# A reordered first stage whose x1 goes out by an accumulating DMA, and a convolution that contracts 64 channels times two taps

**Profile.** One profiled execution on the slowest core, in us unless ns is written; L12 is line 12 of the kernel. 1 busy time (PEld: TensorE's weight loads), 2 busy tenths in 40 slices (PEclk: granted clock), 3 DMA queues, 4 the chain that ended last, 5 costly groups with the idle time before them and its releaser, 6 DMA issues.

```text
span 956.0 us, 19744 instructions
## 1 busy us (share of the span) xinstructions
PE 783.0 (82%) x6876; PEld 617.4 (65%) x6876; DVE 586.4 (61%) x1378; ACT 373.3 (39%) x712; POOL 428.5 (45%) x485
## 2 busy tenths in 40 slices
PE   5789897898989797956219998999999999999700
PEld 3556564565647474724208887999888998889700
DVE  6645556666665757564617686666775666756574
ACT  4242434435353445242105353333443333433342
POOL 2200246544545455565452534554444555444533
PEclk9999998999999999978559999999999999999955
DMA  7310132422222222225833345233453233232486
GB/s 228 112 35 1 50 103 97 156 63 72 83 72 77 78 66 68 62 73 191 318 78 110 57 124 140 44 50 49 122 141 56 44 50 50 46 50 50 81 242 116
DMA packets 76955, 88.65 MB, mean 93 GB/s; under 512 B 18328, under 2 KB 65704, under 8 KB 76784
## 3 DMA queue, kind: packets, MB, share of 16 engines
q1 hardware_dynamic: 52848, 50.87, 17.3%
q0 software_dynamic: 14880, 22.55, 13.5%
q10 hardware_dynamic: 9184, 14.68, 4.6%
HBM read 50.36 MB, written 37.72 MB: 92 GB/s over the span
## 4 chain that ended last, share of the span: by engine, by line
PE 62%; DVE 15%; DMA 6%; issue 5%; POOL 4%; ACT 3%; SPq 2%; DVEq 1%; ACTq 1%; POOLq 0%
PE bank L268 19%; PE bank L270 18%; PE bank L269 18%; DMA front_pool<-in_x 4%; DVE weight_pool L1059 2%; DVE newton_inner L835 2%; PE bank L1384 2%; POOL expert_lists L484 2%; PE bank L1519 1%; DMA weight_pool<-in_W2T 1%; PE bank L1374 1%; PE bank L1309 1%; DVE fin_st L1224 1%; SPq L327 1%; PE bank L1333 1%
## 5 line engine op out<-in xcount | busy, mean ns | idle before, releaser
L784 ACT ACTIVATE r_sb<-bank,b1c 128x256 f32<-128x256 f32 x288 | 119.4, 473 | 236.7 <-PE bank L270 232.3
L583 POOL DMA_INDIRECT moe_sum<-y_w,idcur x72 | 117.9, 1637 | 181.0 <-DVE y_w L1214 161.5
L1201 DVE CAST hnT<-r_sb 128x512 f16<-128x512 f32 x144 | 84.0, 583 | 60.4 <-ACT r_sb L784 55.0
L268 PE MATMUL bank<-xmT,weight_pool 128*128 128x256 f16 x400 | 109.8, 275 | 2.1 <-DVE xmT L1187 1.6
L269 PE MATMUL bank<-xmT,weight_pool 128*128 128x256 f16 x400 | 109.8, 274 | 0.0
L270 PE MATMUL bank<-xmT,weight_pool 128*128 128x256 f16 x400 | 109.8, 274 | 0.0
L268 PE MATMUL bank<-weight_pool,hnT 128*128 128x256 f16 x400 | 109.1, 273 | 0.5 <-DVE hnT L1203 0.5
L270 PE MATMUL bank<-weight_pool,hnT 128*128 128x256 f16 x400 | 109.0, 273 | 0.0
L269 PE MATMUL bank<-weight_pool,hnT 128*128 128x256 f16 x400 | 109.0, 273 | 0.0
L1203 DVE TENSOR_TENSOR hnT<-r_sb,hnT 128x512 f16<-128x512 f32 x144 | 103.3, 717 | 5.0
L268 PE MATMUL bank<-conv_w,hT 128*128 128x128 f16 x512 | 88.7, 220 | 7.0 <-DVE hT L883 7.0
(11 more groups left out here) (265 smaller groups left out, 2179.7 us busy)
## 6 DMA issues: line engine op xcount, KB each, us to landing
xm<-expert_lists SPq DMA_DIRECT2D x37, 256.0 KB, 3.0
front_pool<-in_x SPq DMA_DIRECT2D x16, 512.0 KB, 3.8
weight_pool<-in_W1T ACTq DMA_DIRECT2D x7, 1024.0 KB, 4.9
weight_pool<-in_W2T ACTq DMA_DIRECT2D x7, 1024.0 KB, 8.6
expert_lists<-filler SPq DMA_DIRECT2D x24, 264.0 KB, 2.9
out_x<-x1p SPq DMA_DIRECT2D x8, 512.0 KB, 3.4
moe_sum<-h2x SPq DMA_DIRECT2D x7, 512.0 KB, 2.9
rt_row<-modulation_rows SPq DMA_DIRECT2D x8, 384.0 KB, 4.4
```

The lines of the kernel that those rows point to most:

```text
L268: pe.matmul(ps, sh, mh, start=first, stop=False)
L583: pool.indirect_dma_start(out=moe_acc, out_offset=bass.IndirectOffsetOnAxis(ap=idcur[:, j:j + 1], axis=0), in_=y_w[:, j, :], in_offset=Non ...
L784: act.activation(hf[:, c, :], bank[c // 2][:, (c % 2) * T:(c % 2 + 1) * T], ACT.Relu, bias=b1c[:, e * KF + c:e * KF + c + 1], scale=1 / WS)\
L1201: dve.tensor_copy(hm[:, 0, 2 * q:2 * q + 2, :], pair).then_inc(S["hm_hi"], 1)
```

**Old kernel.**

| what | before |
|---|---|
| time, median of 3 | 956.41 us (956.26 to 960.74) |
| profiled execution, its own time | 957.88 us |
| its span | 956.0 us |
| TensorE matmul busy | 783.0 us (82%) |
| TensorE weight load busy | 617.4 us (65%) |
| VectorE busy | 586.4 us (61%) |
| ScalarE busy | 373.3 us (39%) |
| GpSimd busy | 428.5 us (45%) |
| chain that ended last | PE 62%, DVE 15%, DMA 6%, issue 5%, POOL 4%, ACT 3% |

**Task.**

```python
x = L0_attn_hidden_states                                  # (8, 512, 256)
mod = (_silu(L0_c) @ L0_wmod).reshape(8, 6, 1, -1)
sa, ca, ga, sb, cb, gb = (mod[:, n] for n in range(6))     # ga, gb kept at 0.25 or more in size
h = _layernorm(x) * (1 + ca) + sa
# the mixer
h, gate = split(h @ in_proj_w.T)                           # 512 and 512 channels
conv = grouped_conv(h, conv_w) + conv_b                    # 8 groups of 64 channels, 4 taps, causal
h = residual = conv * silu(gate)
hn = _layernorm(h) * ln_g + ln_b
h = silu(hn @ fc_w.T + fc_b) @ cproj_w.T + cproj_b + residual
x = x + ga * (h @ out_w.T)                                 # called x1 in the kernel
# the experts
h = _layernorm(x) * (1 + cb) + sb
top_w, top_i = softmax(top_2(h @ Wr.T + br))
o = relu(h @ W1.T + b1) @ W2.T + b2                        # of the 2 chosen of 8 experts, times top_w
x = x + gb * (_layernorm(h + o) * gamma + beta)
```

**Modification.**

- The convolution's weights are stored for 8 groups of 64 channels instead of 4 blocks of 128. One matmul contracts 64 channels of two taps at once, over 128 rows, and makes 64 columns. Its input `h_stacked` holds in one half of its rows a group's 64 channels and in the other half the same channels one token later; both halves are copied from `hT` by DMA, 16 copies of 64 rows in each round, issued by SyncE, with one semaphore for each block of 128 channels.
- The row of beta is written to the output ahead, and x1 is added to it by an accumulating DMA from GpSimd, instead of x1 + beta made by GpSimd and stored.
- The low half of xT is made by VectorE instead of GpSimd.
- The order of work in a round is changed on every engine: x of the next element is loaded ahead of xr, `proj_h` 2 comes ahead of the first transpose of hn, fc is parted by a convolution tile, `out_proj` uses banks 5, 0, 1, 5 in turn instead of 5 alone.
- The two weights of a token come from Tanh instead of Sigmoid.
- In the last part VectorE multiplies all eight elements by the gate row, instead of four by GpSimd, and eps is added as the bias of the Sqrt.

```diff
-        hT_all = sb("hT", [P, 2 * KI * (PAD + SEQ)], F16)
+        hT_all = sb("hT", [P, 2 * KI * SEQ], F16)
         hT = hT_all[:, :].rearrange("p (h k n) -> p h k n", h=2, k=KI)
+
+        assert G == P // 2 and TAPS == 4
+        hS_all = sb("h_stacked", [P, 2 * 2 * KI * (PAD + SEQ)], F16)
+        hS = hS_all[:, :].rearrange("p (h g n) -> p h g n", h=2, g=2 * KI)
...
+        OUT_BANK = (5, 0, 1, 5)
...
+                if front:
+                    sp.dma_start(block_rows(out_rows, i), beta_row(i)).then_inc(S["beta_stored"], 16)
+                if pre and not (isinstance(i, int) and i == 0):
+                    sp.wait_ge(S["xn_done"], i + 1)
+                    sp.dma_start(xa[:, :, :], rows_of(x_rows, i + 1)).then_inc(S["xa_loaded"], 16)
+                if front:
+                    for c in range(KI):
+                        sp.wait_ge(S["h_lo"], i * KI + c + 1)
+                        for g in range(2):
+                            for odd in range(2):
+                                rows = slice(((g + odd) % 2) * G, ((g + odd) % 2 + 1) * G)
+                                sp.dma_start(hS[rows, :, 2 * c + g, PAD - odd:PAD - odd + SEQ],
+                                             hT[g * G:(g + 1) * G, :, c, :]).then_inc(H_STACKED[c], 16)
                 if mid:
                     if not (isinstance(i, int) and i == 1):
                         sp.wait_ge(S["x1_done"], (i - 1) * SUB)
                     sp.dma_start(xr[:, :, :], rows_of(x_rows, i - 1)).then_inc(S["xr_loaded"], 16)
                     sp.dma_start(ga_row[:, :], mod_bc(i - 1, 0, 1)).then_inc(S["ga_loaded"], 16)
-                if pre and not (isinstance(i, int) and i == 0):
-                    sp.wait_ge(S["xn_done"], i + 1)
-                    sp.dma_start(xa[:, :, :], rows_of(x_rows, i + 1)).then_inc(S["xa_loaded"], 16)
...
-                    sp.wait_ge(S["x1p_done"], b * SUB + SUB)
-                    sp.dma_start(rows_of(out_rows, b), x1p[:, :, :]).then_inc(S["row_stored"], 16)
                     if not (isinstance(b, int) and b == NB - 1):
...
-            def xT_lo(b):
-                for k in range(KD):
-                    pool.wait_ge(S["xT_hi"], b * KD + k + 1)
-                    pool.tensor_tensor(xT[:, 1, k, :], xT_f[:, k, :], xT[:, 0, k, :], ALU.subtract)\
-                        .then_inc(S["xT_lo"], 1)
...
+
+                    wait_alone(pool, S["x1_done"], (b + 1) * SUB)
+                    wait_alone(pool, S["beta_stored"], (b + 1) * 16)
+                    pool.dma_start(rows_of(out_rows, b), x1[:, :, :], accum_op=ALU.add)\
+                        .then_inc(S["x1_stored"], 16)
...
-                    for j in range(SUB):
-                        pool.tensor_tensor(x1p[:, j, :], x1[:, j, :], rt_row[:, 2, :], ALU.add)\
-                            .then_inc(S["x1p_done"], 1)
...
-                if pre:
-                    xT_lo(i + 1)
...
+                    h_hi(i, 2)
                 if mid:
                     hnT_hi(i - 1, 0)
-                    hnT_hi(i - 1, 1)
-                if front:
-                    h_hi(i, 2)
-                if mid:
-                    hnT_hi(i - 1, 2)
                 if front:
                     h_hi(i, 3)
                 if mid:
-                    hnT_hi(i - 1, 3)
+                    for j in range(1, SUB):
+                        hnT_hi(i - 1, j)
+                if mid:
+                    silu_u(i - 1, 0)
                 if route:
                     b = i - 2
                     act.wait_ge(S["ln_ready"], b + 4)
...
-                if mid:
-                    b = i - 1
-                    for m in range(KD):
-                        act.wait_ge(S["u_ps"], b * KD + m + 1)
-                        if m == 0 and not (isinstance(b, int) and b == 0):
-                            act.wait_ge(S["s_lo"], b * KD)
-                        act.activation(s_f[:, m, :], bank[m][:, :], ACT.Silu, bias=fc_bias[:, m:m + 1],
-                                       scale=1 / WS).then_inc(S["s_f32"], 1)
-                        act.wait_ge(S["s_f32"], b * KD + m + 1)
-                        act.activation(sT[:, 0, m, :], s_f[:, m, :], ACT.Copy).then_inc(S["s_hi"], 1)
                 if isinstance(i, int) and i == 0:
                     mixer_weights_hi()
                 if front:
                     gate(i, 1)
+                if mid:
+                    silu_u(i - 1, 1)
+                if front:
+                    gate(i, 2)
+                if pre:
+                    xn_norm(i + 1)
                 if route:
                     for k in range(KD):
...
+                if front:
+                    gate(i, 3)
                 if pre:
-                    xn_norm(i + 1)
-                if front:
-                    gate(i, 2)
-                if front:
-                    gate(i, 3)
+                    xT_split(i + 1)
...
-                    act.activation(weights[:, 0, :], dlt[:, :], ACT.Sigmoid, scale=-1.0)
-                    act.activation(weights[:, 1, :], dlt[:, :], ACT.Sigmoid).then_inc(S["weights_done"], 1)
-                if pre:
-                    xT_split(i + 1)
+                    act.activation(weights[:, 0, :], dlt[:, :], ACT.Tanh, scale=-0.5)
+                    act.activation(weights[:, 1, :], dlt[:, :], ACT.Tanh, scale=0.5).then_inc(S["weights_done"], 1)
...
+            def xT_lo(b):
+                for k in range(KD):
+                    dve.wait_ge(S["xT_hi"], b * KD + k + 1)
+                    dve.tensor_tensor(xT[:, 1, k, :], xT_f[:, k, :], xT[:, 0, k, :], ALU.subtract)\
+                        .then_inc(S["xT_lo"], 1)
...
                 if front:
                     h_lo(i, 0)
                     h_lo(i, 1)
-                if mid:
-                    hnT_lo(i - 1, 0)
-                    hnT_lo(i - 1, 1)
                 if pre:
                     ln1_stats(i + 1)
                 if front:
                     h_lo(i, 2)
                 if mid:
-                    hnT_lo(i - 1, 2)
+                    hnT_lo(i - 1, 0)
                 if front:
                     h_lo(i, 3)
                 if mid:
-                    hnT_lo(i - 1, 3)
+                    for j in range(1, SUB):
+                        hnT_lo(i - 1, j)
                 if route:
                     ln2_stats(i - 2, 3)
                 ln12(i, pre, route)
                 if isinstance(i, int) and i == 0:
                     mixer_weights_lo()
+                if mid:
+                    s_lo(i - 1, 0)
                 if front:
                     r_tile(i, 0)
                 if mid:
-                    for m in range(KD):
-                        dve.wait_ge(S["s_hi"], (i - 1) * KD + m + 1)
-                        dve.tensor_tensor(sT[:, 1, m, :], s_f[:, m, :], sT[:, 0, m, :], ALU.subtract)\
-                            .then_inc(S["s_lo"], 1)
+                    s_lo(i - 1, 1)
...
+                if pre:
+                    xT_lo(i + 1)
...
-                        pe.wait_ge(S["s_f32"], (b - 2) * KD + m + 1)
+                        pe.wait_ge(S["t_done"], (b - 2) * SUB + m + 2)
...
                     if j == 0:
-                        pe.wait_ge(S["h_lo"], b * KI + c + 1)
-                    for t in range(TAPS):
-                        w = (c * TAPS + t) * P
-                        tt = slice(j * P + t, j * P + t + P)
-                        mm = three(pe, bank[3][:, c * P:(c + 1) * P], (hT[:, 0, c, tt], hT[:, 1, c, tt]),
-                                   (conv_w[:, 0, w:w + P], conv_w[:, 1, w:w + P]), False,
-                                   c == KI - 1 and t == TAPS - 1)
+                        pe.wait_ge(H_STACKED[c], (b + 1) * 64)
+                    for g in (2 * c, 2 * c + 1):
+                        for t in range(0, TAPS, 2):
+                            w = (g * TAPS + t) // 2 * G
+                            tt = slice(j * P + t, j * P + t + P)
+                            mm = three(pe, bank[3][:, g * G:(g + 1) * G], (hS[:, 0, g, tt], hS[:, 1, g, tt]),
+                                       (conv_w[:, 0, w:w + G], conv_w[:, 1, w:w + G]), False,
+                                       g == 2 * KI - 1 and t == TAPS - 2)
...
             def out_proj(b, j):
-                if not (isinstance(b, int) and b * SUB + j == 0):
-                    pe.wait_ge(S["t_done"], b * SUB + j)
                 if j == 0:
+                    if not (isinstance(b, int) and b == 0):
+                        pe.wait_ge(S["t_done"], b * SUB)
                     pe.wait_ge(S["s_lo"], (b + 1) * KD)
+                if j == 3:
+                    pe.wait_ge(S["t_done"], b * SUB + 1)
+                ps = bank[OUT_BANK[j]]
                 t = slice(j * P, (j + 1) * P)
                 for k in range(KI):
...
                     proj_h(i, 0)
                     proj_h(i, 1)
                     proj_gate(i, 0)
+                    proj_h(i, 2)
                 if mid:
                     turn_hn(i - 1, 0)
```

(80 more changed lines are left out.)

63 lines of the change are left out of this document (32 added, 31 removed).

**Predicted.** TensorE and the 7 us it stands idle in a 50.81 us round set the end. 956 us less 41 for narrower matmuls and 12 for idle time gave 903 us, range 886 to 926.

**Outcome.** Change in run time: +3.9%.

The kernel became slower: 995.96 us (median of 4 runs, 990.24 to 999.06) against 958.11 us (4 runs, 956.26 to 960.74), a ratio of 1.039 with a 95% interval of 1.035 to 1.043.

What follows compares the result with a forecast made beforehand.

Steps and rivals of the forecast that it cites:

- the sixteen copies of a round: First stage, each round: about 0.4 us each for SyncE to issue, a few us to land; no wait counted.
- the new order: First-stage rounds: 1 to 2 us of TensorE's 7 us idle come back per round, 12 us in eight rounds.
- the narrower matmuls: Convolution: 64 columns cost about 28 ns instead of 55, saving 5.2 us a round, 41 us over eight, on TensorE's path.
- the forecast's own cover for them: First-stage rounds: turns, a gate product and fc stand ahead of the need for the copies, so no wait is counted.
- VectorE no longer waits 2.8 us for x: First-stage round: the load of x, queued behind the previous round's x1, is issued first, so VectorE's 2.8 us wait shrinks.
- the xT subtraction: First-stage round: moves from GpSimd to VectorE, about 1.5 us.
- The end: Last part: VectorE gates what GpSimd did, 1 us either way.
- The way to the other side: Convolution: late copies make each first tile wait over 7 us in eight rounds, about 963 us; slower given 0.03.

**Why the prediction was wrong.**

The forecast was 903 us, within 886 to 926; the kernel took 995.96 us. Two steps failed. The forecast counted no wait for the sixteen copies of a round; they cost 51.3 us, which is the main cause. And it counted 1 to 2 us a round won by the new order, 12 us in all; the order cost 28.7 us. Both figures are of the first part, up to the start of the last r tile (the VectorE instruction that multiplies a convolution tile by its gate), which came at 404.3 us before and at 448.1 us after, in one profiled execution of each kernel. The 43.8 us between are 28.7 by the order with its other parts, 36.2 less by the narrower matmuls, and 51.3 by the copies.

- **The narrower matmuls: right, but for the set-up.** The forecast said that 64 columns would take 28 ns instead of 55 and save 41 us. They start every 30 ns. With the copies left out, the new kernel reaches its last r tile 36.2 us earlier than the same kernel with the convolution of before: 40.5 us faster from the first r tile on, and 4.3 us later up to it, which the forecast did not have. The 128-column weight load did not hold them. The Trainium skill ("TensorE: Matmul & The Clock Gate", section "Back-to-back issue gap") gives about 25 ns as the floor of one matmul up to 64 columns, and the traces are near it, with an estimated 25 ns for 8 columns (four in 0.24 us, each lasting 0.17) and 30 ns for 64.
- **The copies: the main cause, and missed.** With them left out, the last r tile starts at 396.8 us, 51.3 us earlier; that is more than the narrower matmuls give. The forecast priced them by the issue time of other DMAs (0.4 us) and "a few us to land", one by one, and never asked how long 2 MB a round take. All sixteen move 2 MB; while they moved, between 355.7 and 372.5 us of the trace after, the DMA engines were busy for 0.96 of the time at 219 GB/s, with the x1 accumulation and the scatter of rows in the same window. They began at the first low half of h and ended 17 us later, and the forecast's own cover for them (turns, a gate product, fc) was over at 367 us. Halving the bytes (and with them the packets) at sixteen issues brought the whole kernel to 956.22 us, and the last r tile to 414.6 us, 33.5 us of the 51.3. Merging them into four of four times the size took 16.4 us from the first issue to the last landing instead of 17.2, so with the whole bytes the transfer sets the length; that kernel took 1048.62 us, since its copies started 6 us later and its tile waited for all four. The number of issues sets a floor below it: with half the bytes, sixteen issues took 11.65 of the 13.2 us from the first issue to the last landing.
- **The first round alone takes 17.5 of the 51.3 us.** There no other work hides the copies, and SyncE's queue holds them behind the wait for the modulation rows: the low halves are there at 31 us, the first copy goes out at 48.1, and the first r tile starts at 67.8 us instead of 50.3 without copies. With half the bytes it still starts at 62.7, so 12.4 of the 17.5 us stay when the bytes are halved; how they part between the late start and the sixteen issues was not run apart. The forecast read a middle round and multiplied it by eight. In a middle round the copies and the narrower matmuls cancel: it takes 54.4 us with both and 54.6 with neither. By total, the stacked convolution loses 15.1 us to the one of before in the same order, 21.8 by the first r tile less 6.7 won back.
- **The order: expected to win 12 us, and it costs the first part 28.7 us.** That is the measured distance with the convolution of before in the new order (978.35 us in all). The forecast's reading, that VectorE no longer waits 2.8 us for x, came true, and with it came a shorter way from the last r tile to the first low half (10.9 us instead of 14.0). But TensorE makes the ranks after `out_proj` 2, VectorE in its unchanged order wants them before the last r tile, and the xT subtraction, which the forecast put down as 1.5 us of busy time, stands ahead of the same tile. The last r tile of one round starts at 344.05 us, over 5 us after its convolution tile. From there follow layer norm, the next h and the copies, one after another. With the ranks alone put back the kernel took 980.81 us, 15 us less, of which 7.2 before the last r tile. With ranks and xT subtraction put back, and the convolution of before, it took 959.75 us, the time of before, though x1 still went out by the accumulating DMA; 9.0 us of the first part were still lost there, 5.7 of them ahead of the second round, and won back behind the first part. What loses those was not run apart.
- **The clock: not foreseen, and more by the order than by the copies.** The granted clock averaged 1.00 of 2.4 GHz in a round before and 0.91 after. A round after has two stretches at 1.2 GHz. One of 6.8 us (352.4 to 359.2) lies about the end of the wait of 5.5 us in which TensorE stands for the first low half of h; before, no wait of TensorE in a middle round was over 1.9 us. The same wait and a stretch as long stand in the kernel without copies and in the one with the convolution of before in the new order; there TensorE works 5.23 us of it at half speed, an estimated 2.6 us lost in the round. The other stretch, 3.4 us (372.9 to 376.3) with the matmuls of 512 columns started every 0.42 us instead of 0.22, comes right after the two waits of 1.7 us for the copies, and costs 1.7 us; without copies the way from the first to the last r tile is 23.7 us instead of 25.6. That the waits bring the lower clock is read from this order of events and was not run apart.
- **The end: said to be within 1 us, and won 4.8.** The last of the eight output additions is issued 37.4 us after the last weighted rows instead of 40.0, and ends sooner after that. Which of the parts there does it was not run apart.
- **The way to the other side** that the forecast named was the right one in kind: copies that land late and make the first convolution tile wait over 7 us in each round, for 963 us. Without the copies a middle round is 5.6 us shorter (48.8 us instead of 54.4), and the first round 17.5 us. It was given little weight, and it left out that the order could lose as well.

What stays open is how the low rate of these copies parts between causes. Four large ones, moving alone, reached 170 GB/s at a DMA share of 0.97, where a load of x from DRAM, moving alone, reached 258 GB/s at 0.82. With every copy written at an offset that is a multiple of 64 bytes the last r tile came 10.5 us earlier (one run), so the 4 and 6 bytes of offset are one cause. Each copy reads 64 rows and writes 64 rows of the on-chip memory. The Trainium skill ("SBUF — State Buffer", section "Door 1: The DMA port swizzle") says that a transfer reaches only the ports of its partitions, and 64 in one half are 8 of 16, which by its 436 GB/s would be an estimated 218 GB/s for one such copy at a time. The 170 GB/s lie below that, as they would; a copy across all 128 rows was not run. How much of the delay is the collision with the x1 accumulation was not run apart either, nor were fewer copies that start with the first low half.

**What to carry to other kernels.**

Price a copy inside the chip by its bytes over the rate that such a copy reaches while the rest of the round's DMA runs, and set it against the time that the consumer leaves it; a landing time of one DMA says nothing of sixteen. Add up the issues as well, which here are a floor of some 10 us for sixteen. Price the first round on its own, where nothing hides them and where the issuing queue may stand behind another wait. When the order of one engine is changed, follow each result that another engine reads in its old order: a short step moved behind a long one (the ranks, 0.3 us of matmuls) can hold up a tile that has been ready for 5 us. Read the granted clock with it: the wait that this makes for TensorE had a stretch at half clock about it.

**What the runs showed of the hardware.**

- Copies of 512 KB from 64 rows of the on-chip memory to 64 rows ran at 170 GB/s with nothing beside them and the DMA engines busy for 0.97 of the time (a copy landed after 10.2 us), where 512 KB of x from DRAM to 128 rows moved at 258 GB/s with the engines busy for 0.82 (and landed after 4.1 us, the median of the changed kernel).
- SyncE took some 0.6 us or more to issue one of these copies, with 64 KB as with 128 KB, and 0.39 us for a load of x; issues took up to 2.71 us while the DMA engines were busy (16 in 14.17 us, with half the bytes in 11.65).
- Rows at offsets that are multiples of 64 bytes instead of 4 and 6 bytes into rows of 1,030 bytes were worth 10.5 us over 128 copies of 128 KB (one run).
- Float16 matmuls with a fresh 128-column weight load each started every 30 ns at 64 columns and every 55 ns at 128, at the full clock.
- A stretch of 6.8 us at half of TensorE's clock lay about the end of a wait of 5.5 us, and one of 3.4 us behind two waits of 1.7 us with a short tile between them.
- Tanh beside Silu took no table loads in the rounds, where Sigmoid beside Silu took 12 of 1.28 us each; what that is worth in time was not run apart.
